# A bitonic sort, rounds without staging copies and TensorE a round ahead in a four-layer graph network

**Trace summary.** The page is one execution under the profiler, slowest core; times in us unless marked ns, Lnnn a source line. Parts: engine busy times, 40 slices in busy tenths (PEclk is TensorE's granted clock), DMA queues, the critical chain, the costliest instruction groups (busy, mean ns, idle before and its releaser), DMA issues. The chain is left out here.

```text
span 3481.7 us, 104297 instructions
## 1 busy us (share of the span) xinstructions
PE 2602.9 (75%) x39008; PEld 1821.7 (52%) x39008; DVE 2814.3 (81%) x4112; ACT 2162.1 (62%) x2510; POOL 386.7 (11%) x452
## 2 busy tenths in 40 slices
PE   4666999999999997653000049999999999985663
PEld 2333666666666665432000037777777777764331
DVE  9666999999999992355698979999999999975235
ACT  4666888888888882102300059999999999961111
POOL 5000111111111112123111110000000000001000
PEclk8888999999999995555555579999899999975676
DMA  3785434344343431000000000000000000010000
GB/s 111 192 204 152 103 92 104 92 101 99 94 103 91 103 89 74 0 2 0 9 11 9 7 6 7 7 6 6 6 7 6 6 6 6 6 54 3 3 0 24
DMA packets 365764, 173.84 MB, mean 50 GB/s; under 512 B 313073, under 2 KB 354866, under 8 KB 365106
## 3 DMA queue, kind: packets, MB, share of 16 engines
q1 hardware_dynamic: 365714, 173.17, 19.8%
HBM read 72.31 MB, written 42.99 MB: 33 GB/s over the span
## 5 line engine op out<-in xcount | busy, mean ns | idle before, releaser
L490 DVE TENSOR_SCALAR cmps<-bank 128x1024 bf16<-128x1024 f32 x768 | 940.6, 1225 | 82.3 <-PE bank L534 42.4
L534 PE MATMUL bank<-home,still 128*128 128x512 bf16 x3072 | 914.9, 379 | 23.6 <-DMA home<-u_rows 22.4
L472 ACT ACTIVATE cmps<-bank 128x1024 bf16<-128x1024 f32 x768 | 787.2, 1025 | 199.9 <-PE bank L534 199.6
L510 PEld LDWEIGHTS red<-one_v,cmps 128*128 128x128 bf16 x12288 | 527.0, 96 | 351.9 <-issue 0.8
L1056 ACT ACTIVATE q_above<-q_diff,q_tiny 128x1024 bf16<-128x1024 f32 x512 | 586.9, 1147 | 28.4 <-PE q_diff L1133 28.4
L1093 DVE TENSOR_TENSOR q_clips<-q_clips,q_apart 128x4096 bf16<-128x4096 bf16 x256 | 585.1, 2286 | 18.4 <-ACT q_clips L1061 9.8
L1161 PEld LDWEIGHTS q_aggp<-gaps,q_clips 128*128 128x128 bf16 x16384 | 505.2, 97 | 140.4 <-issue 61.2
L1061 ACT CAST q_clips<-q_cnt 128x1024 bf16<-128x1024 f32 x512 | 528.0, 1031 | 52.3 <-PE q_cnt L1148 46.5
L510 PE MATMUL red<-one_v,cmps 128*128 128x4 bf16 x12288 | 526.4, 165 | 0.6 <-DVE cmps L490 0.3
L1161 PE MATMUL q_aggp<-gaps,q_clips 128*128 (+1 forms) x16384 | 510.4, 165 | 19.1 <-DVE q_clips L1099 18.9
L1099 DVE TENSOR_SCALAR q_clips<-q_clips 128x6144 bf16<-128x6144 bf16 x256 | 448.6, 1753 | 0.0
(11 more groups left out here) (254 smaller groups left out, 2679.4 us busy)
## 6 DMA issues: line engine op xcount, KB each, us to landing
still<-away SPq DMA_DIRECT2D x128, 384.0 KB
still<-v_rows SPq DMA_DIRECT2D x128, 144.0 KB
weights<-wstage SPq DMA_DIRECT2D x16, 768.0 KB, 6.0
one_v<-weights SPq DMA_DIRECT2D x64, 192.0 KB, 2.8
u_rows<-ustage SPq DMA_DIRECT2D x16, 576.0 KB, 5.2
v_rows<-vstage SPq DMA_DIRECT2D x16, 576.0 KB, 7.3
home<-u_rows SPq DMA_DIRECT2D x256, 36.0 KB
home<-in_adjT SPq DMA_DIRECT2D x2, 4096.0 KB, 16.5
```

The lines of the kernel that those rows point to most:

```text
L472: act.activation(cmps[:, n % CMPS].rearrange("p l (h j) -> p h l j", h=2), bank[:, n % RING], ACT.Sign).then_inc(signed, 1)
L490: dve.tensor_scalar(cmps[:, n % CMPS].rearrange("p l (h j) -> p h l j", h=2), bank[:, n % RING], 0.0, None, ALU.is_gt).then_inc(compared, 1)
L510: last = pe.matmul(red[:, 4 * h:4 * h + 4], cmps[:, n % CMPS, l], one_v[:, p, h], start=False, stop=True, skip_group_check=True)
L534: last = pe.matmul(bank[:, n % RING, half], still[0:DEPTH[half], p, half, n], moving[0:DEPTH[half], half, c, :, b], start=True, stop=True)
```

**Timings so far.**

| | before |
|---|---|
| median of 3 runs | 3475.05 us (3460.77 to 3480.82) |
| profiled execution, its own time | 3484.23 us |
| its span | 3481.7 us |
| PE busy | 2602.9 us (75%) |
| DVE busy | 2814.3 us (81%) |
| ACT busy | 2162.1 us (62%) |
| POOL busy | 386.7 us (11%) |

**Computes.**

```
x = layernorm(x + L0(x))   # edge network: hm = sum_j relu(...) * mask, 192 wide;  hm @ W2 + deg * b2
x = layernorm(x + L1(x))   # batch norm, X = Hn @ W + b, leaky_relu(X - sqrt(d) * (A @ (X / sqrt(d))))
x = layernorm(x + L2(x))   # weighted 0.25/0.5/0.75 quantiles of each feature over the neighbours,
                           #   then relu(out @ W1 + b1) @ W2 + b2
x = layernorm(x + L3(x))   # two-layer MLP messages, A @ m, then a GRU cell:
                           #   r, z = sigmoid(gi + gh); n = tanh(i_n + r * h_n); (1 - z) * n + z * h
```

**Patch.**

- edge_mlp writes its result hm as two tensors, 128 and 64 wide; edge_out transposes them directly (the narrow parts of two graphs together) and multiplies those by a block-diagonal W2 tail.
- edge_out, graph_conv and gru lose the staging copies; quantile_out keeps its sum on GpSimd. All rounds are written out instead of looped, and TensorE transposes the next round ahead of a round's products.
- gru orders three rounds into each other, with three xT and two msgT buffers.
- The sort becomes a bitonic network over two halves of 16 pairs. All columns are copied first and the table is filled after them; gaps are taken per half and transposed without a staging copy into a tile of their own.

```diff
-                    link(gp.tensor_tensor(out=t.hm[:, flat(g), :].rearrange("p o h -> p (o h)"), in0=rv[:], in1=part[:], op=ALU.subtract))
+                    for hm, at in ((t.hm_wide, slice(0, P)), (t.hm_rest, slice(P, HID))):
+                        link(gp.tensor_tensor(out=hm[:, flat(g), :].rearrange("p o h -> p (o h)"), in0=rv[:, at], in1=part[:, at], op=ALU.subtract))
...
+
+            def turn(j, p):
+                at_least(pe, copied, 2 * (j - 1))
+                for a in range(2):
+                    g = N * j + 2 * a
+                    for q in range(2):
+                        pe.transpose(hTp[:, p, 2 * q + a], t.hm_wide[:, g + q], t.eye[:])
+                    last = pe.transpose(hTp[:, p, 4 + a], t.hm_rest[:, g:g + 2].rearrange("p g h -> p (g h)"), t.eye[:])
                 last.then_inc(turned, 1)
+
+            def product(j, p):
                 pe.wait_ge(copied, 2 * (j + 1))
-                if not isinstance(j, int):
-                    pe.wait_ge(work, 2 * (j - 1))
-                for g in range(N):
-                    pe.matmul(y[:, p, g * C:(g + 1) * C], hT[:, 0, g], w2[:, 0], start=True, stop=False)
-                    last = pe.matmul(y[:, p, g * C:(g + 1) * C], hT[0:C, 1, g], w2[0:C, 1], start=False, stop=True)
+                at_least(pe, work, 2 * (j - 1))
+                for a in range(2):
+                    at = 2 * C * a
+                    pe.matmul(y[:, p, at:at + 2 * C], hT[:, p, 2, a], w2two[:].rearrange("p q c -> p (q c)"),
+                              start=a == 0, stop=False, skip_group_check=True)
+                    for q in range(2):
+                        last = pe.matmul(y[:, p, at + C * q:at + C * q + C], hT[:, p, q, a], w2[:], start=False, stop=True,
+                                         skip_group_check=True)
                 last.then_inc(made, 1)
+
+            pe.wait_ge(w_in, 64)
+            turn(0, 0)
+            for j in range(B // N):
+                if j + 1 < B // N:
+                    turn(j + 1, (j + 1) % 2)
+                product(j, j % 2)
...
+                at_least(act, made, j - 1)
+                act.copy(hT[:, p, 0:2].rearrange("p q a k -> p (q a k)"), hTp[:, p, 0:4].rearrange("p x k -> p (x k)")).then_inc(copied, 1)
+                act.copy(hT[:, p, 2].rearrange("p a k -> p (a k)"), hTp[:, p, 4:6].rearrange("p x k -> p (x k)")).then_inc(copied, 1)
...
-                    last = pe.matmul(zp[:, p, g * C:(g + 1) * C], astage[:, p, g], yw[:, p, g], start=True, stop=True)
+                    last = pe.matmul(zp[:, p, g * C:(g + 1) * C], t.adjT[:, N * j + g], yw[:, p, g], start=True, stop=True)
...
+            def turn(j, p):
                 at_least(pe, copied, j - 1)
                 for g in range(N // 2):
-                    last = pe.transpose(hTp[:, p, g * P:(g + 1) * P], hstage[:, p, 2 * g:2 * g + 2].rearrange("p g c -> p (g c)"), t.eye[:])
+                    at = N * j + 2 * g
+                    last = pe.transpose(hTp[:, p, g * P:(g + 1) * P], hn[:, at:at + 2].rearrange("p g c -> p (g c)"), t.eye[:])
                 last.then_inc(turned, 1)
...
+            pe.wait_ge(work, 10)
+            turn(0, 0)
+            for j in range(ROUNDS):
+                if j + 1 < ROUNDS:
+                    turn(j + 1, (j + 1) % 2)
+                product(j, j % 2)
+                if j > 0:
+                    neighbours_sum(j - 1, (j - 1) % 2)
...
+        xcol = sb("xcol", [P, PAIRS, P], F32)
+        even, odd = sb("even", [P, PART, P], F32), sb("odd", [P, PART, P], F32)
...
+        MERGES = [(size, dist) for size in (2, 4, 8, 16, 32, 64, 128) for dist in (64, 32, 16, 8, 4, 2, 1) if dist < size]
+        COMPARES = [4 if size < P else 2 for size, _ in MERGES]
+        PER = sum(COMPARES) + 2
...
+            for n in range(FOUR):
+                link = chain(gp, xsplit, XPER * n)
+                q, x = n % 2, xcol[:, 4 * n:4 * n + 4]
+                gp.wait_ge(xkept, n + 1)
+                if n >= 2:
+                    gp.wait_ge(parts_out[q], PARTS_OUT * (n // 2))
+                link(gp.tensor_tensor(out=xparts[:, q, 0], in0=x, in1=nil[:], op=ALU.add))
+                link(gp.tensor_tensor(out=xrest[:], in0=x, in1=xparts[:, q, 0], op=ALU.subtract))
                 link(gp.tensor_tensor(out=xparts[:, q, 1], in0=xrest[:], in1=nil[:], op=ALU.add))
                 link(gp.tensor_tensor(out=xrest[:], in0=xrest[:], in1=xparts[:, q, 1], op=ALU.subtract))
                 link(gp.tensor_tensor(out=xparts[:, q, 2], in0=xrest[:], in1=nil[:], op=ALU.add))
-            turns(gp, body)
-            gp.wait_ge(split, 2)
-
-            def turn(j, p):
-                at_least(gp, gturned, j - 1)
-                gp.tensor_copy(gstage[:, p], gap[:, bass.ds(4 * j, 4)]).then_inc(gstaged, 1)
-            for j in range(PAIRS // 4):
-                turn(j, j % 2)
+            gp.memset(t.qstill[:], -1.0).then_inc(set_gp, 1)
+            gp.memset(t.qmoving[0:32], 0.0).then_inc(set_gp, 1)
...
+            for n in range(FOUR):
+                at_least(pe, xkept, n - 1)
+                for a in range(4):
+                    pair = 2 * (4 * n + a)
+                    last = pe.transpose(colp[:, n % 2, a], t.xs[:, pair:pair + 2].rearrange("k g c -> k (g c)"), t.eye[:])
+                last.then_inc(turned, 1)
+            for n in range(FOUR):
+                pe.wait_ge(work, PER * (4 * n // PART + 1))
+                at_least(pe, gkept, n - 1)
+                for a in range(4):
+                    last = pe.transpose(gapp[:, n % 2, a], gap[:, 4 * n + a], t.eye[:])
...
+            for h in range(HALVES):
+                pairs = slice(PART * h, PART * h + PART)
+                dve.wait_ge(xkept, FOUR // HALVES * (h + 1))
+                done, src = PER * h, xcol[:, pairs]
+                for n, (size, dist) in enumerate(MERGES):
+                    dst = S[:, pairs, 1:P + 1] if n == len(MERGES) - 1 else (even, odd)[n % 2][:]
+                    if size < P:
+                        cut = lambda v: v.rearrange("p a n -> p (a n)").rearrange("p (x d s t j) -> p d t x s j", d=2, s=size // (2 * dist), t=2, j=dist)
+                    else:
+                        cut = lambda v: v.rearrange("p a (s t j) -> p t a s j", s=P // (2 * dist), t=2, j=dist).unsqueeze(1)
+                    a, b = cut(src), cut(dst)
+                    if n:
+                        dve.wait_ge(work, done)
+                    for d in range(2 if size < P else 1):
+                        for k, op in enumerate((ALU.max, ALU.min)):
+                            dve.tensor_tensor(out=b[:, d, k ^ d], in0=a[:, d, 0], in1=a[:, d, 1], op=op).then_inc(work, 1)
+                            done += 1
+                    src = dst
+                dve.wait_ge(work, done)
+
+                dve.wait_ge(xsplit, XPER * FOUR // HALVES * (h + 1))
+                dve.tensor_tensor(out=gap[:, pairs, 1:P], in0=S[:, pairs, 2:P + 1], in1=S[:, pairs, 1:P], op=ALU.subtract).then_inc(work, 1)
+                dve.tensor_copy(gap[:, pairs, 0], S[:, pairs, 1]).then_inc(work, 1)
+                assert done + 2 == PER * (h + 1), done
...
+            turn(0)
+            first(0)
+            turn(1)
+            second(0)
+            messages(0)
+            for j in range(ROUNDS):
+                if j + 1 < ROUNDS:
+                    first(j + 1)
+                if j + 2 < ROUNDS:
+                    turn(j + 2)
+                gates_of(j, j % 2, 0)
+                if j + 1 < ROUNDS:
+                    second(j + 1)
+                gates_of(j, j % 2, 1)
+                if j + 1 < ROUNDS:
+                    messages(j + 1)
...
+            keep(0)
+            rectify(0)
+            keep(1)
+            for j in range(ROUNDS):
+                p = j % 2
+                message(j, p)
+                if j + 1 < ROUNDS:
+                    rectify(j + 1)
+                if j + 2 < ROUNDS:
+                    keep(j + 2)
+                if j > 0:
+                    act.wait_ge(mixed, j)
+                    act.activation(tanh_new[:, 1 - p], new[:, 1 - p], ACT.Tanh).then_inc(tnew, 1)
                 act.wait_ge(gated, j + 1)
                 at_least(act, done, 6 * (j - 1))
                 act.activation(th[:, p], gates[:, p, :, 0:2], ACT.Tanh, scale=0.5).then_inc(thalf, 1)
...
+            front(0)
+            for j in range(ROUNDS):
+                if j + 1 < ROUNDS:
+                    front(j + 1)
+                if j > 0:
+                    update(j - 1, (j - 1) % 2)
+                gate(j, j % 2)
+                mix(j, j % 2)
+            update(ROUNDS - 1, 1)
```

More of the change, by code:

```diff
@@ L575, in _ @@
             sp.wait_ge(adj_in, 16)
[L577 to L583, removed]
         @block.gpsimd
         def _(gp):
-            gp.memset(nil[:], 0.0).then_inc(set_gp, 1)
-            gp.wait_ge(set_gp, 1)
-            def body(j, p):
-                if not isinstance(j, int):
-                    gp.wait_ge(turned, j - 1)
```

(200 more changed lines are left out.)

118 lines of the change are left out of this document (46 added, 72 removed).

**Estimate beforehand.** Between the two large pair stages, engines wait for each other in short rounds at clock 0.50 to 0.75. Sort 161, edge_out 55, graph_conv 17, quantile_out 18 and gru 105 sum to minus 356 us: 3118 us, range 3045 to 3190.

**After the run.** The edit saved 12.0% of the run time.

The changed kernel takes 3050.5 us (median, 3049.33 to 3067.15) against 3471.64 us before: a ratio of 0.8799, 95% interval 0.8759 to 0.884, 421 us less. The profiled executions have spans of 3481.7 and 3049.7 us, 432 us apart.

The account below looks back on a forecast made before the run.

Parts of the forecast that it names:

- Sort: mechanism right: Sort stage: a bitonic network replaces max and replace, 412 us before and 251 us after, minus 161 us.
- 50 us were added: Sort: allowance for VectorE operations reading two SBUF operands beside GpSimd's column splits, 1053 ns against 425 in graph_conv.
- The feared ending: Sort: strided compares at a quarter of the contiguous rate turn 150 us into 600, time about 3570 us; slower 0.02.
- the step that failed: edge_out: rounds of 8.0 us fall to about 4.6 us of TensorE without waits for copies, minus 55 us.
- another step: graph_conv: rounds taken as 4.8 us before and 3.7 after, minus 17 us.
- a hidden wait: quantile_out: priced like graph_conv, minus 18 us.
- gru: mechanism right in the main: gru: ScalarE and VectorE steps hide behind another round's gate matmuls, 13.7 us a round to about 7.1, minus 105 us.

**Why the total was nearly right and two stages were not.**

The change took 421 us off 3471.64 where 356 were forecast; 3050.5 us lies in the range of 3045 to 3190 us, 5 us above its lower edge. Between the two traces 432 us went: the sort gave 20 us more than forecast, edge_out 37, graph_conv 27, quantile_out 7, and gru 15 less. So the range held narrowly, by its width. The main cause is the sort, with 181 of the 432 us: with only the old sort put back the kernel took 3229.4 us, and its stage went from 249.6 back to 427.7 us. The rest came from the rounds of the four other stages, 251 us, and their order is the larger part of it. With the old order in gru alone the kernel took 3138.7 us, and the stretch between the layer norms around gru was 88 us longer. With TensorE's transposes put back directly ahead of their own round's products in the other three stages it took 3127.2 us, 77 us more by the medians (93 between the traced spans).

**Sort: mechanism right, gain 20 us too small.** From the layer norm to the last cast 412 us were reckoned before and 406.8 measured, 251 after and 226.0 measured (1497.7 to 1723.7 us). The compares of 512 elements were priced at 0.69 us; four in a row take 2.50 us, 0.63 each. For GpSimd's work beside them 50 us were added; the first half's compares, beside it, take 109.2 us and the second half's, with GpSimd idle, 71.6, so it cost 38 us. The mechanism is the one taken from graph_conv: VectorE reading two SBUF operands and GpSimd take turns. The Trainium skill's page "SBUF — State Buffer" (SBUF: two separate sides) calls this an exclusive lock that a VectorE operation with two SBUF inputs meets only against a GpSimd operation that reads SBUF; the trace agrees, with 6.42 us a step beside GpSimd's adds and 2.50 us beside its 13.74 us fill. Not all of the 181 us is the network. By the two traces 131 us are the compares in place of max and replace (183.1 us, with the first half's gaps, against 313.7), 39 us come from copying the columns before the table is filled (VectorE has its first columns 5.0 us after the layer norm instead of 44.3), and 11 us from the tail; the run with the old sort undoes all three at once. The feared ending, strided compares at a quarter of the rate, did not come: the second half's steps take 2.50 us at every distance from 1 to 32, but for its first, which took 4.09.

**edge_out: the step that failed.** The forecast took 4.6 us of TensorE's time for a round without waits. That is about the price at a granted clock of 0.50, carried from a stage that waits into one that doesn't: with the order undone a round at 0.50 takes 5.05 us, 4.1 without its wait. The measured rounds take about 1.9 us at 1.00 (2.4 GHz), and the layer norm starts 29 us after the bias product instead of 125. With the order undone and everything else kept, TensorE waited 0.95 us in each round, fourteen of the sixteen rounds ran at 0.50 and the stage took 74 us. (Sixteen rounds of 4.6 us also make 74, by chance: that count leaves out most of the first round, and the other rounds contain a wait that the forecast had taken out.) With the wait filled by ten useless transposes the clock was 1.00, the round 3.16 us and the stage 48.7. So of the 45 us that the order buys here, 25 are the clock and 20 the wait itself, in these traces. The last rounds without filling say the same: once the clock had risen to 1.00, with the wait unchanged, they took 3.17 us. The Trainium skill's page "TensorE: Matmul & The Clock Gate" (What's actually happening) says that the slow state is the default and that activity releases it; the trace agrees with it, since the changed kernel's passes start at 0.50 after 10.1 us without work and run without gaps at 1.00 from 1333 us on. With 0.95 us of waiting in each round the rise came only 72 us after the first pass.

**graph_conv: another step, on VectorE.** 17 us were forecast, as rounds of 3.7 us after 4.8, and 44 came: the rounds took 5.33 us before and take 2.70. VectorE now goes through them without a gap, 2.73 us each in stretches at 0.50 as in stretches at 1.00 (TensorE needs 2.87 at 0.50), so the clock is worth little here. The forecast gave no working for its 3.7 us. It did not name what it had priced for the sort, the turns that VectorE and GpSimd take: with the staging copies gone two VectorE operations of each round fell from 1053 and 754 ns to 425 and 426, 15 us in all. With the order undone the stretch from layer norm to layer norm is 126.1 us, against 155.8 before and 111.7 after: about 30 us are the staging copies and loops and 14 us the order, without which VectorE waits for TensorE 18.9 us in all.

**quantile_out: right size, by chance.** 18 us were forecast from a hidden wait, 25 came. In the kernel before, the first eleven rounds take some 4.6 us at 0.50 and the last five, from 3170.6 us on, some 2.7 us at 1.00, with a wait of about half a microsecond (0.46 to 0.61 us) in all sixteen:

```profile
3166.06 2.07 PE L1249 MATMUL m_hp<-m_oT,m_w 128*128 128x256 f32 x4 [0.53 <-ACT m_oT L1263]
...
3173.35 1.13 PE L1249 MATMUL m_hp<-m_oT,m_w 128*128 128x256 f32 x4 [0.54 <-ACT m_oT L1263]
```

In the changed kernel a round takes 2.2 us at 0.98. Hiding the wait is therefore worth about 0.5 us a round, some 8 us, and most of the rest is the clock, which the forecast did not count. With the order undone the clock did not rise at all in this stage, the rounds stayed at 4.57 us, and the stage was longer than in the kernel before.

**gru: mechanism right in the main, 15 us too large.** The forecast was 7.1 us a round from 13.7. From the first gate addition to the last the fifteen steps are 7.85 us each (2895.6 to 3013.3 us), from 13.75 before. The order brought the gain, but how much of it is overlap is not shown: the granted clock is 0.93 where it was 0.75 before and with the old order put back, and no run separates the two. For what was missed the trace points to ScalarE's program order: the tanh of one round stands ahead of the next round's message copy, and TensorE waits for that copy:

```profile
2949.65 0.38 PE L1308 MATMUL g_msgp<-home,g_m 128*128 128x256 f32 x1
...
2951.23 0.63 ACT L1373 ACTIVATE g_th<-g_gates 128x512 f32<-128x512 f32 x1 [5.11 <-DVE g_gates L1400]
2951.77 0.77 ACT L1356 ACTIVATE g_msgT<-g_msgp 64x256 f32<-64x256 f32 x2
...
2952.59 1.31 PE L1316 MATMUL g_gatesp<-g_wi,g_msgT 128*128 128x512 f32 x2 [1.91 <-ACT g_msgT L1356]
2953.69 1.91 PE L1317 MATMUL g_gatesp<-g_wh,g_xT 128*128 128x512 f32 x2
```

The message is ready at about 2950.0 us, its copy starts only behind the tanh, TensorE has waited 1.91 us, and its next matmuls run slower (1.91 us for a pair that takes 1.02 a round later). Over the stage this wait is 27.3 us. Another order on ScalarE wasn't tried.

What stays open is what lets the clock rise within a stage whose waits stay the same, after 14 rounds of edge_out with the order undone and after 11 of quantile_out before. The kernel without the order in those three stages also varies: its four executions lie between 3117 and 3145 us with mean clocks of 0.859 to 0.870, and only the slowest has a trace, so in which stage the others ran faster can't be told. The 93 us and the split of 25 and 20 us in edge_out are those of this trace.

**What to carry to other kernels.**

Before pricing a stage whose waits on TensorE will go, look at the granted clock of its rows: durations read at 0.50 may halve when the clock rises, as edge_out's did. Then ask which engine sets the round once the waits are gone: in graph_conv it is VectorE, and the clock hardly matters. Where GpSimd only copies tiles for others to read, taking the copy away pays twice, since while it runs it also holds up VectorE operations that read two SBUF operands. To test whether a wait costs by itself or through the clock, fill it with work that nothing reads.

**What was not expected of the hardware.**

- The same rounds with the same wait ran at either clock: in quantile_out before the change, with 0.46 to 0.61 us of waiting in every round, eleven at 0.50 and then five at 1.00. The clock made a round of some 4.6 us one of 2.7; hiding the wait took off another half microsecond.
- In two traced executions ten extra passes a round shortened a stage from 74.0 to 48.7 us.
- VectorE's float32 compares ran at the same speed at every distance of the network from 1 to 32, 2.50 us for four of 512 elements; only the first step, every fourth element of the fresh columns, took 4.09.
